# First pair of a two-layer graph kernel: aggregations between the two gathers' parts, the edge load ahead of the degree load, other orders

## The chip, the cores and the metric

One core of a Trainium2 chip. The metric is the device time of one execution in microseconds; of the kernel before, the median of 3 runs.

## The reference, cut to what matters

16 graphs of 512 nodes with 128 features. The first layer is a normalised graph convolution, the second a sum of a 17-tap convolution over the nodes and of messages weighted by a distance matrix, put through a gated unit. A layer norm follows each.

```
adj_hat = adj + eye(N);  d = sum(adj_hat, -1) ** -0.5
out0 = relu(((d[:, None] * adj_hat * d[None, :]) @ X) @ W.T + b)
x = layernorm(x + out0)
h = bn1(conv1d(x, conv1_w, 1 tap)); h = relu(h)
x_conv = relu(bn2(conv1d(h, conv2_w, 17 taps)) + x)
s = x @ w_se.T + b_se;  A = exp(-dist(s, s)) * mask            # mask is all ones
msg = relu(x @ w_msg.T + b_msg);  x_nmp = A @ msg
gi = concat(x_conv, x_nmp) @ w_ih.T + b_ih;  gh = x @ w_hh.T + b_hh
r, z = sigmoid(gi_r + gh_r), sigmoid(gi_z + gh_z);  n = tanh(gi_n + r * gh_n)
x = layernorm(x + (1 - z) * n + z * x)
```

In this kernel the second layer's distance matrix is multiplied by the adjacency with its self loops taken out again, as the model feeds it (the step is called mask).

## The kernel before, in words

The graphs are worked two at a time: eight pairs of two slots. Everything of a pair lies in SBUF, features on the partitions where products are made. The program is written engine by engine: TensorE, ScalarE (ACT), VectorE (DVE), GpSimd (POOL) and the DMA queue of SyncE (SP) each have a body(pair) that lists their steps in order, and semaphores link them. An engine executes its list in order; a step that waits holds back all that stand behind it. Nothing plans the order: it is the order in the text. The bodies are software pipelined: body(pair) holds the second layer of this pair and the first layer of the next. step(p, s) below means the step for pair p, slot s.

Steps that the change and the prediction speak of, by engine:

- SP: load_degrees (L273, adjN, 1 MB, waits for the previous degree step, since there is one buffer), load_edges (L278, adjT, 1 MB, waits for the mask of the previous pair in this slot, em_ok), restore_edges (L283, 256 KB, after the aggregation), load_nodes.
- ScalarE: degree (L655, row sums of adjN, four activations), exps (L761, exponentials of the distances from four PSUM banks, 128 x 2048), far_hi and mixed_hi (the high halves of the convolution's signals), weights_hi (L667, high halves of the weights), message_out, conv2_out (L771, xch), gather_out (L779, nmh), aggregate_out (L671), x1_norm.
- VectorE: mask (L1032, em times adjT), weights_lo (L1249, the remainders of the weights' halves), mixed_lo, scale_in (L909, the nodes times the inverse root of the degree), combine_near, combine_far and combine_mixed (L1043 to L1070, sums of the convolution's parts), xc_lo (L1072), nm_lo (L1078, the remainder of the gathered messages), first_layer_out, first_layer_sum and first_layer_norm (L920 to L938).
- POOL: degrees (L1315, inverse root of the row sums, L1313), add_self_loops (L1318, adds the identity to adjT once it has landed).
- TensorE: conv2 in five parts (L440), distance (L468), gather (L480, four products of messages and em), aggregate (L373, four products of adjT and the scaled nodes), aggregate_through (L380, times W), then the gates R, hidden N, Z and input N (gate, L491).

Products in fp32 are written as three: high by high, remainder by high, high by remainder (split3, L346). Gate R of a slot waits for xch, xcl, nmh and nml of that slot. distance(p, 1) waits for exps(p, 0), as both use the same four banks. aggregate(p, s) waits for loops_ok (POOL) and yd_ok (scale_in); aggregate_through waits for aggregate_out. In pair 0 the weights are still being made: conv2 part 4 waits for the remainders of C1 and C3, exps(0, 1) too.

```
L576                conv2(pair, 4, first)
L577                pe.wait_ge(exp_ok, after(pair, 1))
L578                gather(pair, 0)
```

## Time and profile before

| | |
|---|---|
| median of 3 runs | 435.34 us (434.63 to 435.43) |
| the profiled execution's own time | 435.29 us |
| its span | 433.5 us |
| granted TensorE clock | 0.998 of full speed |
| TensorE busy | 418.1 us, 96% of the span |
| VectorE, ScalarE, GpSimd busy | 353.3, 265.6, 145.3 us |
| DMA | 48.71 MB, mean 112 GB/s |

How to read it: the span is the time from the first to the last instruction of the profiled execution; its own time is 1.79 us more, for what lies around it. A row of the timeline gives the start, the duration, engine, line, operation, what it writes and reads, how many, and in brackets how long the engine had been idle before it and whose signal ended that. Ends of matmuls are modelled, so back-to-back products overlap in their records; the chain of waits shows them end to end. Line numbers are those of the kernel before.

### The profile page before, as it was taken

What the parts mean: (1) busy time and instruction counts of PE and PEld (TensorE: products, weight loads), DVE (VectorE), ACT (ScalarE), POOL (GpSimd) and SP (SyncE); (2) the same over time, 40 slices, a digit from 0 to 9 for tenths busy, and PEclk for the clock granted to TensorE, in tenths of its full rate; (3) what the DMA queues carried; (4) which work ended last, traced back from release to release, by engine and by line L of the source; (5) the groups of instructions that cost most, each with busy time, mean ns of one, the idle gap of its engine ahead of it and who ended that gap; (6) DMA issues with size and microseconds to landing.
All of it is one profiled execution on the core that took longest, in us unless ns stands there. A gap on an engine that the chain in (4) does not pass through costs nothing.

```text
span 433.5 us, 7032 instructions
## 1 busy us (share of the span) xinstructions
PE 418.1 (96%) x2333; PEld 323.4 (75%) x2333; DVE 353.3 (82%) x894; ACT 265.6 (61%) x538; POOL 145.3 (34%) x160
## 2 busy tenths in 40 slices
PE   7989989999999999999999999999999999999993
PEld 5858737897488956898478975899578984889673
DVE  2488977899679986899689987899878996799845
ACT  3278744765576845776556755768457746666434
POOL 1260142326142171424432271323523252421313
PEclk9999999999999999999999999999999999999999
DMA  8950544016330446107350255305361173000011
GB/s 298 355 174 2 192 124 147 25 57 235 103 119 25 151 141 192 52 1 240 105 166 24 98 194 135 110 2 192 119 183 41 14 273 87 17 2 2 2 50 48
DMA packets 42789, 48.71 MB, mean 112 GB/s; under 512 B 1664, under 2 KB 25856, under 8 KB 42624
## 3 DMA queue, kind: packets, MB, share of 16 engines
q1 hardware_dynamic: 42752, 48.25, 34.4%
q8 instruction: 19, 0.31, 0.3%
q14 instruction: 18, 0.15, 0.1%
HBM read 44.05 MB, written 4.19 MB: 111 GB/s over the span
## 4 chain that ended last, share of the span: by engine, by line
PE 86%; DVE 4%; DMA 3%; ACT 3%; POOL 1%; SPq 1%; issue 1%; DVEq 0%; ACTq 0%; POOLq 0%
PE ps L348 17%; PE ps L349 16%; PE ps L350 16%; PE ps L485 12%; PE ps L377 10%; PE ps L425 3%; PE ps L383 3%; DMA xT<-in_xT 2%; PE ps L561 2%; PE ps L405 2%; PE ps L478 1%; PE ps L435 1%; PE ps L367 1%; DMA adjT<-in_adjT 1%; DVE em L1036 1%; ACT w2h L669 1%
## 5 line engine op out<-in xcount | busy, mean ns | idle before, releaser
L1313 POOL TENSOR_TENSOR rstd<-rstd,neg_half 128x4 f32<-128x4 f32 x32 | 50.8, 1586 | 135.4 <-DVE rstd L907 133.4
L348 PE MATMUL ps<-sig_h,w2h 128*128 128x256 f32 x320 | 92.9, 290 | 0.8 <-issue 0.8
L349 PE MATMUL ps<-sig_l,w2h 128*128 128x256 f32 x320 | 90.8, 284 | 0.0
L350 PE MATMUL ps<-sig_h,w2l 128*128 128x256 f32 x320 | 90.7, 283 | 0.0
L348 PEld LDWEIGHTS ps<-sig_h,w2h 128*128 128x128 f32 x320 | 60.6, 189 | 4.3 <-issue 2.8
L349 PEld LDWEIGHTS ps<-sig_l,w2h 128*128 128x128 f32 x320 | 60.4, 189 | 0.3
L350 PEld LDWEIGHTS ps<-sig_h,w2l 128*128 128x128 f32 x320 | 60.4, 189 | 0.0
L485 PE MATMUL ps<-em,msg 128*128 128x512 f32 x128 | 57.4, 592 | 0.0
L377 PE MATMUL ps<-adjT,yd 128*128 128x512 f32 x112 | 49.6, 594 | 2.2 <-POOL adjT L1321 2.2
L1360 POOL TENSOR_TENSOR gate_tiles<-gate_tiles,x1T 128x512 f32<-128x512 f32 x16 | 23.8, 1490 | 61.8 <-DVE gate_tiles L1099 56.7
L377 PEld LDWEIGHTS ps<-adjT,yd 128*128 128x128 f32 x112 | 20.7, 189 | 30.0 <-issue 22.5
L769 ACT ACTIVATE em<-ps 128x2048 f32<-128x2048 f32 x16 | 30.0, 1875 | 17.7 <-PE ps L478 14.7
L485 PEld LDWEIGHTS ps<-em,msg 128*128 128x128 f32 x128 | 23.2, 190 | 23.5 <-issue 23.5
L776 ACT ACTIVATE xch<-gc 128x512 fp32r<-128x512 f32 x16 | 16.8, 1098 | 38.9 <-DVE gc L1069 38.9
L1036 DVE TENSOR_TENSOR em<-em,adjT 128x2048 f32<-128x2048 f32 x16 | 36.6, 2290 | 2.0 <-ACT em L769 2.0
L664 ACT ACTIVATE adjN<-adjN 128x513 f32<-128x513 f32 x60 | 36.9, 619 | 1.0 <-DMA adjN<-in_adjN 1.0
L1313 POOL TENSOR_TENSOR dinv<-deg,neg_half 128x4 f32<-128x4 f32 x16 | 20.0, 1249 | 46.0 <-ACT adjN L664 41.5
L643 ACT ACTIVATE xN<-xN,shift,rstd 128x128 f32<-128x128 f32 x62 | 25.6, 485 | 14.5 <-POOL shift L1327 14.5
L927 DVE SCALAR_TENSOR_TENSOR yd<-ps,dinv,b_rep 128x128 f32<-128x128 f32 x64 | 17.9, 342 | 19.0 <-PE ps L383 17.1
L643 ACT ACTIVATE mixed<-ps,shift,rstd 128x128 f32<-128x128 f32 x60 | 22.4, 466 | 1.1 <-POOL shift L1327 1.1
L348 PE MATMUL ps<-x1h,whhh 128*128 128x512 f32 (+1 forms) x49 | 21.7, 443 | 0.0
L1321 POOL TENSOR_TENSOR adjT<-adjT,first_weights 128x512 f32<-128x512 f32 x14 | 18.2, 1301 | 8.2 <-DMA adjT<-in_adjT 8.2
(168 smaller groups left out, 966.1 us busy)
## 6 DMA issues: line engine op xcount, KB each, us to landing
adjT<-in_adjT SPq DMA_DIRECT2D x15, 1024.0 KB, 5.5
adjN<-in_adjN SPq DMA_DIRECT2D x14, 1024.0 KB, 5.8
adjT<-in_adjT SPq DMA_DIRECT2D x18, 256.0 KB, 3.7
xN<-in_xN SPq DMA_DIRECT2D x16, 256.0 KB, 2.8
out<-mixed SPq DMA_DIRECT2D x15, 256.0 KB, 2.6
em<-in_w2T SPq DMA_DIRECT2D x1, 1088.0 KB, 10.5
adjN<-in_adjN SPq DMA_DIRECT2D x2, 512.0 KB, 3.9
gate_tiles<-in_staged SPq DMA_DIRECT2D x1, 576.0 KB, 10.1
```

The costliest lines, as they stand in the source:

```text
L348: nc.tensor.matmul(o, wh, parts[0], start=start, stop=False)
L349: nc.tensor.matmul(o, wh, parts[1], start=False, stop=False)
L350: return nc.tensor.matmul(o, wl, parts[0], start=False, stop=stop)
L377: mm = nc.tensor.matmul(bank(ADJ_BANK[s]), yd[s][:, mb, :], adjT[s][:, mb, :], start=mb == 0, stop=mb == NB - 1)
L485: mm = nc.tensor.matmul(bank(GATHER_BANK[s]), msg[:, s, b, 0:D], em[s][:, b, :], start=b == 0, stop=b == NB - 1)
L643: i = nc.scalar.activation(out_[:, b, :], src[:, b, :], ACT.Identity, bias=sh[:, b:b + 1], scale=rs[:, b:b + 1])
L664: i = nc.scalar.activation(adjN[:, b, :], adjN[:, b, :], ACT.Copy, accum_out=deg[s][:, b:b + 1])
L769: nc.scalar.activation(em[s].rearrange("p a b -> p (a b)"), ps[:, 4:8, :].rearrange("p a b -> p (a b)"), ACT.Exp, scale=2.0).then_inc(exp_ ...
L1036: nc.vector.tensor_tensor(em[s], em[s], adjT[s][:], ALU.mult).then_inc(em_ok, 1)
L1313: nc.gpsimd.tensor_tensor(out_, src, neg_half[:, 0:out_.shape[1]], ALU.pow).then_inc(done, 1)
L1321: nc.gpsimd.tensor_tensor(self_loops[s], self_loops[s], ident.unsqueeze(1).to_broadcast([P, NB, P]), ALU.add).then_inc(loops_ok, 1)
L1360: nc.gpsimd.tensor_tensor(kept[s], kept_factor[s], x1T[par][s], ALU.mult).then_inc(kept_ok, 1)
```

## The change

All of it is in pair 0 (first); the other pairs' lists stay as they are. TensorE: aggregate(1, 0) follows gather(0, 0), then half of gather(0, 1), aggregate_through(1, 0), aggregate(1, 1), the other half of the gather, aggregate_through(1, 1). SP: load_edges(1, 0) ahead of load_degrees(1, 1). ScalarE: the two mixed_hi ahead of exps(0, 0), and the gates' high halves ahead of degree(1, 1). VectorE: C1's remainder ahead of mask(0, 0), both combine_mixed ahead of the gates' remainders, and each nm_lo behind one first-layer norm.

```diff
@@ sync, body @@
-                    load_degrees(pair + 1, 1, True)
-                    load_edges(pair + 1, 0, True)
+                    if first:
+                        load_edges(1, 0, True)
+                        load_degrees(1, 1, True)
+                    else:
+                        load_degrees(pair + 1, 1, True)
+                        load_edges(pair + 1, 0, True)
@@ tensor @@
-            def gather(pair, s):
+            def gather(pair, s, start=0, stop=NB):
...
-                for b in range(NB):
+                for b in range(start, stop):
                     mm = nc.tensor.matmul(bank(GATHER_BANK[s]), msg[:, s, b, 0:D], em[s][:, b, :], start=b == 0, stop=b == NB - 1)
-                mm.then_inc(nm_mm, 1)
+                if stop == NB:
+                    mm.then_inc(nm_mm, 1)
@@ tensor, body @@
                 gather(pair, 0)
-                if not last:
-                    aggregate(pair + 1, 0)
-                    aggregate(pair + 1, 1)
-                    aggregate_through(pair + 1, 0)
-                gather(pair, 1)
-                if not last:
-                    aggregate_through(pair + 1, 1)
+                if first:
+                    aggregate(1, 0)
+                    gather(0, 1, 0, NB // 2)
+                    aggregate_through(1, 0)
+                    aggregate(1, 1)
+                    gather(0, 1, NB // 2)
+                    aggregate_through(1, 1)
+                else:
...
@@ scalar, body @@
                     far_hi(0, 1, True)
-                    exps(0, 0, True)
                     mixed_hi(0, 0, True)
                     mixed_hi(0, 1, True)
+                    exps(0, 0, True)
                     degree(1, 0)
...
-                if not last:
-                    degree(pair + 1, 1)
                 if first:
                     act.wait_ge(staged_in, 16)
                     weights_hi(CONV2_WEIGHTS, GATE_WEIGHTS)
+                if not last:
+                    degree(pair + 1, 1)
@@ vector, body @@
+                    weights_lo(up_to("A3"), up_to("C1"))
                     mask(0, 0)
-                    weights_lo(up_to("A3"), CONV2_WEIGHTS)
+                    weights_lo(up_to("C1"), CONV2_WEIGHTS)
...
                 combine_mixed(pair, 0)
+                combine_mixed(pair, 1)
                 if first:
                     weights_lo(CONV2_WEIGHTS, GATE_WEIGHTS)
-                combine_mixed(pair, 1)
...
-                nm_lo(pair, 0)
+                if not first:
+                    nm_lo(pair, 0)
                 if not last:
                     first_layer_out(pair + 1, 0)
                     first_layer_sum(pair + 1, 0)
                     first_layer_norm(pair + 1, 0)
-                nm_lo(pair, 1)
+                if first:
+                    nm_lo(0, 0)
+                else:
+                    nm_lo(pair, 1)
                 if not last:
                     first_layer_out(pair + 1, 1)
                     first_layer_sum(pair + 1, 1)
                     first_layer_norm(pair + 1, 1)
+                if first:
+                    nm_lo(0, 1)
```

TensorE, pair 0, from the gathers to the first gate product, before (em with msg is a gather, adjT with yd an aggregation, first_weights with xT an aggregate_through; the digit is the slot; an x4 is one step's four products):

```order
L485 MATMUL ps<-em,msg 128x512 x4
L377 MATMUL ps<-adjT0,yd0 128x512 x4
L377 MATMUL ps<-adjT1,yd1 128x512 x4
L383 MATMUL ps<-first_weights,xT0 128x128 x4
L485 MATMUL ps<-em,msg 128x512 x4
L383 MATMUL ps<-first_weights,xT1 128x128 x4
L348 MATMUL ps<-x1h_0,whhh 128x512
```

The same place in the changed kernel (its lines stand 4 further down here):

```order
L489 MATMUL ps<-em,msg 128x512 x4
L381 MATMUL ps<-adjT0,yd0 128x512 x4
L489 MATMUL ps<-em,msg 128x512 x2
L387 MATMUL ps<-first_weights,xT0 128x128 x4
L381 MATMUL ps<-adjT1,yd1 128x512 x4
L489 MATMUL ps<-em,msg 128x512 x2
L387 MATMUL ps<-first_weights,xT1 128x128 x4
L352 MATMUL ps<-x1h_0,whhh 128x512
```

The second gather is cut in two, and the aggregation of slot 1 moved from its place behind that of slot 0 to between the halves.

VectorE, from the second mask of pair 0 to the remainder nml0, before:

```order
L1036 TENSOR_TENSOR em<-em,adjT1 128x2048
L1067 SCALAR_TENSOR_TENSOR gc<-ps,bn_fac,gc 128x512
L1069 TENSOR_TENSOR gc<-gc,gate_tiles 128x512
L1252 SCALAR_TENSOR_TENSOR wihl<-gate_tiles,wihh 128x768
L1252 SCALAR_TENSOR_TENSOR whhl<-gate_tiles,whhh 128x384
L1067 SCALAR_TENSOR_TENSOR gc<-ps,bn_fac,gc 128x512
L1069 TENSOR_TENSOR gc<-gc,gate_tiles 128x512
L918 TENSOR_TENSOR yd1<-xN1,dinv1 128x512
L1075 SCALAR_TENSOR_TENSOR xcl0<-gc,xch0 128x512
L1075 SCALAR_TENSOR_TENSOR xcl1<-gc,xch1 128x512
L1080 TENSOR_TENSOR nml0<-ps,nmh0 128x512
L927 SCALAR_TENSOR_TENSOR yd0<-ps,dinv0,b0_rep 128x128 x4
```

and in the changed kernel, from the second combine_mixed on:

```order
L1082 TENSOR_TENSOR gc<-gc,gate_tiles 128x512
L1272 SCALAR_TENSOR_TENSOR wihl<-gate_tiles,wihh 128x768
L1272 SCALAR_TENSOR_TENSOR whhl<-gate_tiles,whhh 128x384
L931 TENSOR_TENSOR yd1<-xN1,dinv1 128x512
L1088 SCALAR_TENSOR_TENSOR xcl0<-gc,xch0 128x512
L1088 SCALAR_TENSOR_TENSOR xcl1<-gc,xch1 128x512
L940 SCALAR_TENSOR_TENSOR yd0<-ps,dinv0,b0_rep 128x128 x4
L947 SCALAR_TENSOR_TENSOR xN0<-yd0,xN0 128x512
L914 BN_STATS stats0<-xN0 128x6 x4
L917 BN_AGGR mv0<-stats0 128x2 x4
L920 TENSOR_SCALAR rstd0<-mv0 128x4
L921 TENSOR_SCALAR shift0<-mv0 128x4
```

The two gate remainders (wihl, whhl) moved behind the second combine_mixed, and the remainder nml0 moved behind the whole norm of the next pair's slot 0.

ScalarE, from the last two conv2 weights to the end of degree(1, 1), in the changed kernel:

```order
L682 ACTIVATE w2h<-em 128x512 x2
L711 ACTIVATE sig_h<-far0 128x264
L711 ACTIVATE sig_h<-far1 128x264
L711 ACTIVATE sig_h<-mixed0 128x528
L711 ACTIVATE sig_h<-mixed1 128x528
L782 ACTIVATE em<-ps 128x2048
L677 ACTIVATE adjN,deg0<-adjN 128x513 x4
L782 ACTIVATE em<-ps 128x2048
L747 ACTIVATE msg<-msg 128x4x128 x2
L682 ACTIVATE wihh<-gate_tiles 128x768
L682 ACTIVATE whhh<-gate_tiles 128x384
L677 ACTIVATE adjN,deg1<-adjN 128x513 x4
```

Before, the first exponential stood ahead of the two mixed signals, and degree(1, 1) ahead of wihh and whhh.

## Rows read from the trace of the kernel before

**Rows 1.** The page's chain that ended last, share of the span by engine.

```profile
PE 86%; DVE 4%; DMA 3%; ACT 3%; POOL 1%; SPq 1%; issue 1%; DVEq 0%; ACTq 0%; POOLq 0%
```

**Rows 2.** TensorE's waits from 70 us to the end: us in total, times, longest.

```profile
PE ps L547 <- POOL gate_tiles L1360: 0.7, 1, 0.7
```

**Rows 3.** The chain of waits, in order of time: start us, us, what.

```profile
54.14 5.35 DMA adjT<-in_adjT
...
61.09 3.70 PE ps L377 x8
...
65.68 3.44 PE ps L485 x8
...
70.00 0.24 PE ps L348
```

**Rows 4.** Timeline of TensorE, 40 to 60 us: start us, us, what.

```profile
44.18 0.51 PE L478 MATMUL ps<-nmh,dL 32*128 32x512 f32 x4
45.20 0.36 PE L348 MATMUL ps<-sig_h,w2h 128*128 128x256 f32 x1 [0.51 <-issue]
...
51.63 3.60 PE L485 MATMUL ps<-em,msg 128*128 128x512 f32 x8
56.68 3.70 PE L377 MATMUL ps<-adjT,yd 128*128 128x512 f32 x8 [1.45 <-POOL adjT L1321]
```

**Rows 5.** Timeline of ScalarE, 36 to 72 us.

```profile
41.33 1.89 ACT L769 ACTIVATE em<-ps 128x2048 f32<-128x2048 f32 x1 [1.19 <-DVE w2l L1252]
43.11 1.17 ACT L698 ACTIVATE sig_h<-mixed 128x528 fp32r<-128x528 f32 x2
...
52.48 0.63 ACT L664 ACTIVATE adjN<-adjN 128x513 f32<-128x513 f32 x1 [0.96 <-DMA adjN<-in_adjN]
...
59.33 2.09 ACT L776 ACTIVATE xch<-gc 128x512 fp32r<-128x512 f32 x2 [3.14 <-DVE gc L1069]
...
61.81 0.57 ACT L673 ACTIVATE xT<-ps 128x512 f32<-128x512 f32 x1
```

**Rows 6.** Timeline of VectorE, 36 to 72 us.

```profile
45.02 2.29 DVE L1036 TENSOR_TENSOR em<-em,adjT 128x2048 f32<-128x2048 f32 x1
47.22 1.29 DVE L1252 SCALAR_TENSOR_TENSOR w2l<-em,w2h 128x512 fp32r<-128x512 f32 x2
48.43 0.68 DVE L918 TENSOR_TENSOR yd<-xN,dinv 128x512 f32<-128x512 f32 x1
...
51.81 2.30 DVE L1036 TENSOR_TENSOR em<-em,adjT 128x2048 f32<-128x2048 f32 x1
...
60.47 2.37 DVE L1075 SCALAR_TENSOR_TENSOR xcl<-gc,xch 128x512 fp32r<-128x512 f32 x2 [0.57 <-ACT xch L776]
...
65.80 1.12 DVE L927 SCALAR_TENSOR_TENSOR yd<-ps,dinv,b_rep 128x128 f32<-128x128 f32 x4 [2.36 <-PE ps L383]
...
69.78 0.69 DVE L1080 TENSOR_TENSOR nml<-ps,nmh 128x512 fp32r<-128x512 f32 x1 [0.49 <-ACT nmh L781]
```

**Rows 7.** Timelines of SP and, last row, of POOL, 40 to 60 us.

```profile
46.75 0.37 SPq L276 DMA_DIRECT2D adjN<-in_adjN  x1
47.33 7.18 SPq L281 DMA_DIRECT2D adjT<-in_adjT  x2
...
55.12 1.50 POOL L1321 TENSOR_TENSOR adjT<-adjT,first_weights 128x512 f32<-128x512 f32 x1 [6.94 <-DMA adjT<-in_adjT]
```

**Rows 8.** Timelines of POOL (two rows) and VectorE (two), pair 1.

```profile
94.45 1.01 POOL L1313 TENSOR_TENSOR dinv<-deg,neg_half 128x4 f32<-128x4 f32 x1 [3.54 <-ACT adjN L664]
100.66 3.05 POOL L1313 TENSOR_TENSOR rstd<-rstd,neg_half 128x4 f32<-128x4 f32 x1 [5.20 <-DVE rstd L907]
...
100.56 2.29 DVE L1036 TENSOR_TENSOR em<-em,adjT 128x2048 f32<-128x2048 f32 x1
...
109.10 1.77 DVE L918 TENSOR_TENSOR yd<-xN,dinv 128x512 f32<-128x512 f32 x1 [0.91 <-POOL dinv L1313]
```

**Rows 9.** The page's DMA issues: engine, count, KB each, us to landing.

```profile
em<-in_w2T SPq DMA_DIRECT2D x1, 1088.0 KB, 10.5
```

More of the change, by code:

```diff
@@ L578, in body @@
                 gather(pair, 0)
-                if not last:
-                    aggregate(pair + 1, 0)
-                    aggregate(pair + 1, 1)
-                    aggregate_through(pair + 1, 0)
-                gather(pair, 1)
-                if not last:
-                    aggregate_through(pair + 1, 1)
+                if first:
[7 more added lines that the diff above has]
+                    if not last:
+                        aggregate(pair + 1, 0)
+                        aggregate(pair + 1, 1)
+                        aggregate_through(pair + 1, 0)
+                    gather(pair, 1)
+                    if not last:
+                        aggregate_through(pair + 1, 1)
                 if first:
@@ L821, in body @@
                     weights_hi(CONV2_WEIGHTS, GATE_WEIGHTS)
+                if not last:
+                    degree(pair + 1, 1)
                 conv2_out(pair, 0, first)
```

## The prediction

> **What bounds the kernel now.** I read the chain of waits first. TensorE makes up 86% of the chain that ended last [rows 1], so the other engines matter only where TensorE stands still for them. The list of TensorE's waits then says where: from 70 us to the end it waited once for another engine, 0.7 us in the tail [rows 2]. A microsecond won before the first gate of pair 0 is therefore not eaten by a later wait of TensorE, as the trace stands, and a microsecond lost there is lost for good. The edit touches pair 0 only, so the whole question is when the first gate product of pair 0 starts. Today that is at 70.00 us [rows 3].
>
> The chain shows why: the transfer of the second edge matrix starts at 54.14 and takes 5.35 us, POOL adds the self loops, aggregate(1, 1) starts at 61.09, then come aggregate_through(1, 0), gather(0, 1) at 65.68 (3.44 us) and aggregate_through(1, 1), and the gates at 70.00 [rows 3]. The timeline of TensorE shows two holes, 1.45 us ahead of aggregate(1, 0) and 0.71 us ahead of aggregate(1, 1) (started 61.09, where the first aggregation's 3.60 us after 56.68 would have let it start at about 60.3) [rows 3, 4]. The convolution ends where gather(0, 0) starts, at 51.63 [rows 4]. From there the two gathers (3.44 each), two aggregations (3.44 each, 3.60 to 3.70 after a hole) and two aggregate_throughs (70.00 less 65.68 less 3.44 is 0.88 each) are 15.5 us of work: without holes the gates would start at 67.2. At most 2.8 us is to be had.
>
> **Part 1: exps(0, 0) behind mixed_hi, on ScalarE.** Today exps(0, 0) runs from 41.33 to about 43.1 and the two mixed_hi follow, 1.17 us together [rows 5]. Turned round, the first mixed_hi waits for VectorE's mixed signals and both end near 43.2; exps(0, 0) then ends at about 45.0, 1.9 us later than now. Two things wait for it. distance(0, 1) needs it: it starts at 44.18 now [rows 4] and then at about 45.05. It takes 0.5 us, and conv2 part 3, which starts at 45.20 now (it waits for mixed_lo, which end where mask(0, 0) starts, 45.02) [rows 4, 6], starts at 45.55. Parts 3 and 4 take 6.43 us now, from 45.20 to 51.63, of which I put 0.1 down to part 4's wait for the remainders of C1 and C3 (ready at 48.5 [rows 6]; at 48.0 in the new order): the convolution ends at about 51.85, **0.2 us later**. mask(0, 0) needs it too: VectorE is busy until then with mixed_lo, which end at 44.45, 0.6 us sooner than today, and one C remainder (0.65 us, half of the 1.29) [rows 6]. The mask runs from 45.05 to 47.3, as today. degree(1, 0) follows exps, and ends at 47.45 instead of 46.75, where it releases SP today [rows 7]. POOL's inverse root takes 1.0 us alone [rows 8] and has a remainder on VectorE beside it until 47.95; scale_in(1, 0) waits for it until 48.95, where it starts at 48.43 today [rows 6]. So combine_near, combine_far and mask(0, 1) come 0.5 us later: the mask runs from 52.35 to 54.6 (51.81 now) [rows 6], and the second edge load is issued at 54.65 instead of 54.14.
>
> **Part 2: edges (1, 0) ahead of the degree load (1, 1), on SP.** Today the degree load is issued at 46.75 and the edge load at 47.33; they land at 52.48 (ScalarE's wait for adjN ends) and 55.12 (POOL's wait for adjT ends) [rows 5, 7]. The pair thus takes 8.35 us from its first issue, the first of it 5.7. Turned round, the first issue waits for mask(0, 0), 47.35; the second waits for degree(1, 0), 47.45, which is no loss. The edges land at 53.0, the degree rows at **55.7, 3.2 us later than now**.
>
> The edges at 53.0 would let POOL add its self loops by 54.5 (1.50 us [rows 7]). But mask(0, 1) is then running on VectorE with two operands in SBUF. The trace has that meeting: a POOL inverse root that starts 0.1 us after a mask takes 3.05 us, one beside an operation with a PSUM operand takes 1.01 [rows 8]; so it waited the mask out. I let POOL wait until 54.6 and add 1.5: the loops are there at 56.1, and aggregate(1, 0) starts at 56.15 instead of 56.68, 0.8 us after gather(0, 0) (55.35). The Trainium skill, SBUF — State Buffer, "Who interferes with whom", has this as a rule against the change: a VectorE instruction with two SBUF inputs and a GpSimd instruction that reads SBUF exclude each other, and the one issued second is blocked. The 3.05 us agree. Without the rule aggregate(1, 0) would start at 55.35, but ScalarE's 61.3 of part 3 would still hold the gates at 68.2.
>
> **Part 3: what the late degree rows hold up.** On ScalarE both gate halves now stand ahead of degree(1, 1), so these two conversions fall into the wait for the rows, 3.2 us longer than today's 0.96, and cost nothing. degree(1, 1) runs from 55.7 to 58.2 (2.5 us, as degree(1, 0), from the end of mixed_hi at 44.2 to SP's issue at 46.75 [rows 5, 7]). Behind it are queued xch(0, 0), xch(0, 1), gather_out(0, 0) and aggregate_out(1, 0): from 59.33 to 61.81 for the first three and 0.57 for the last [rows 5], so 3.05 us, and aggregate_through(1, 0) can start at **61.3**. VectorE must have done both combine_mixed by 58.2 for that: they end at about 58.0, as the weights' remainders no longer stand between them. Their cover is thin, 0.2 us.
>
> On TensorE: aggregate(1, 0) 56.15 to 59.75, first half of gather(0, 1) 1.72, to 61.45, aggregate_through(1, 0) to 62.35. The split itself costs nothing: same 4 products, no new wait. aggregate(1, 1) needs the second edges (54.65 plus 5.35, landed 60.0 [rows 3]), the self loops and scale_in(1, 1). POOL takes the inverse root first (58.25, held by a remainder to 58.8, done about 60.0), then the loops, 60.05 to 61.55. scale_in(1, 1) meets that addition: the same step one pair later took 1.77 us [rows 8], against 0.68 for scale_in(1, 0) [rows 6], so it ends near 61.9. Both are in time for 62.35. Then 3.44 (to 65.8), 1.72 (67.5), 0.88: the gates could start at 68.4.
>
> **Part 4: the remainder of the gathered messages behind the first norm.** Gate R waits for nm_lo(0, 0), which now follows first_layer_out, sum and norm (1, 0). VectorE: scale_in ends 61.9, the two xc_lo take 2.1 (to 64.0; 2.37 today with their collision [rows 6]), the first-layer steps of 65.80 to 69.29 today (0.49 us ahead of nm_lo's 69.78), 3.5 us, start then, since aggregate_through(1, 0) is done at 62.35, and end at 67.5; nm_lo 0.65: **68.2**. It nearly ties with TensorE's 68.4. Further on VectorE reaches the gates' work later behind gate R than today, since nm_lo(0, 0) at 0.65 us now lies close ahead of the second norm. Between 0 and 0.65 us could be lost by that; I take nothing, as TensorE has no wait on VectorE in this stretch today [rows 2]. If that cover is gone, the late one is x1_lo(1, 0), which conv1(1, 0) waits for.
>
> **Sum.** Gates at 68.4 to 68.5 instead of 70.00: 1.5 us won. The parts: +0.2 for the later convolution, -0.65 for the first hole (1.45 to 0.8), -0.7 for the second, and about -0.35 for a second pipeline start and small gaps (51.63, 15.5 of work and holes of 2.2 make 69.3, not 70.00; half of that difference I take to go with the second hole). The profiled execution took 435.29 us, the median of the runs is 435.34, so they stand alike: **433.8 us**. About 0.2% (0.87 us) is what a measurement of this kernel tells from no change.
>
> The unknown is the landing of the degree rows. Lower end: they land 5.7 us after their issue as a first transfer does, at 53.15. Then ScalarE and VectorE hold nothing and TensorE is held by the self loops alone: 68.4, or 67.4 if those are early too, which is the first rival. Upper end: the worst landing in the trace, 10.5 us for the taps [rows 9], which is the slower rival. I take 55.7 because the same two transfers in the other order are the nearest rows. The Trainium skill, DMA: Bandwidth & Descriptors, "Anatomy of one DMA", gives about 2.0 us fixed plus bytes over 436 GB/s for a transfer from GpSimd's queue. An estimate by it would have 2 MB landed 6.8 us after the first issue, at 54.2, and the gates near 68.4 all the same, or 67.4 with early self loops: 1.6 to 2.6 us won. The trace's 5.35 and 8.35 us are longer than that.
>
> **Rivals.**
> - More is won. The exclusion costs POOL nothing in this place, or the degree rows land before 54.5. Then TensorE runs on from 51.85 with 15.5 us of work, gates at 67.4: 2.6 us won, 432.7 us. For it: the edges are there at 53.0, well ahead of 55.35. Against: the 3.05 us row. 14%.
> - Nothing to tell. VectorE becomes the bound in front of gate R: scale_in(1, 1), both xc_lo, the whole norm and only then nm_lo(0, 0). The tie has no slack, so an inverse root that is held longer (0.9 us by a weights' remainder), or a combine_mixed that meets the self-loop addition and so delays xch, goes straight to gate R. 0.7 to 1.5 us later, gates at 69.1 to 69.9: 434.5 to 435.3 us. For it: three POOL operations in this stretch stand beside VectorE operations with two SBUF operands. Against: ScalarE's and VectorE's chains here were added up from rows that hold such meetings. 20%, a quarter of it still faster by over 0.2%.
> - Slower. The degree load, second in the queue, lands much later because a third load (edges 1, 1) joins it, as the taps did with 10.5 us [rows 9]. From 47.45 that is 57.95; if its bytes go mixed with those of the third load, up to 2.65 us (8.35 less 5.7) come on top, 60.6. Past 57.2 the gain is gone; past 58.1 the kernel is slower by over 0.2%, since degree(1, 1) and all of part 3 behind it move with the landing. In the middle, at 59.3, the gates start at 72.05: 437.4 us. For it: three 1 MB loads within 7.3 us. Against: the third is issued when the second has a microsecond left. 8%.
> - The change does not do what it says: the edge load is issued no sooner than now since it waits for mask(0, 0) just as before (47.33). That much is certain; only the place in the queue changes, and that is what part 2 counts.
>
> **Chances.** Forecast 58%, more won 14%, nothing to tell 20%, slower 8%. Faster by over 0.2%: 0.77; within: 0.15; slower: 0.08. The range goes from the first rival's 432.8 to 434.9, in the middle of the second's.
>
> **What the new profile would show.** Right: conv2 ends near 51.9; aggregate(1, 0) starts near 56.15, released by POOL; degree(1, 1) starts near 55.7, released by the transfer; aggregate_through(1, 0) near 61.45, with ScalarE ready at 61.3; gate R near 68.4; no new wait of TensorE after it. Wrong: degree rows landing after 57, gate R released by nml, self loops at 54.5, or TensorE waits in the gates of pair 0 or in pair 1 that today are not there.

## The result, and the profile after

The changed kernel takes 433.09 us (median of 5 runs, 433.01 to 433.33) against 435.34 us before, a ratio of 0.9951 [0.9935, 0.9966] (the ratios are estimated from all runs of a set, so they are not quite the quotients of the medians). A second set of 12 runs of the same code, taken beside 31 of the kernel before, gave 433.23 against 435.09 us: 0.9959 [0.9945, 0.9972], so 1.8 us won, between 1.2 and 2.4. The forecast was 433.8, that is 1.5 us won. The profiled execution took 433.19 us, with a span of 431.4.

First TensorE, from the first gather to the first gate product of pair 0. It answers to [rows 4]; the columns are those of the timelines before.

```profile
51.37 3.60 PE L489 MATMUL ps<-em,msg 128*128 128x512 f32 x8
55.24 3.70 PE L381 MATMUL ps<-adjT,yd 128*128 128x512 f32 x8 [0.27 <-POOL adjT L1341]
58.78 1.88 PE L489 MATMUL ps<-em,msg 128*128 128x512 f32 x4
60.69 1.16 PE L387 MATMUL ps<-first_weights,xT 128*128 128x128 f32 x8
61.69 3.60 PE L381 MATMUL ps<-adjT,yd 128*128 128x512 f32 x8
65.12 1.88 PE L489 MATMUL ps<-em,msg 128*128 128x512 f32 x4
...
67.65 0.48 PE L352 MATMUL ps<-x1h,whhh 128*128 128x512 f32 x1
```

Of the two holes of [rows 4] and [rows 3], 1.45 and 0.71 us, one of 0.27 is left, ahead of aggregate(1, 0). Between the first half of the gather and aggregate_through(1, 0) some 0.2 us more are lost: the half takes 1.72 us and so ends at 60.5, the step starts at 60.69. (In the second profile of the same code, same_after, it starts at 61.65, 1.73 us after the half: nothing is lost there.) aggregate(1, 1) follows with no bracket at all. Gate R starts at 67.65 in this view, 69.76 before.

ScalarE, the answer to [rows 5]:

```profile
36.08 0.55 ACT L733 ACTIVATE gate_tiles<-ps,bn_fac 128x256 f32<-128x256 f32 x1
...
41.42 1.34 ACT L711 ACTIVATE sig_h<-mixed 128x528 fp32r<-128x528 f32 x2 [1.82 <-DVE mixed L978]
...
55.11 0.63 ACT L677 ACTIVATE adjN<-adjN 128x513 f32<-128x513 f32 x1 [3.50 <-DMA adjN<-in_adjN]
...
57.58 2.11 ACT L789 ACTIVATE xch<-gc 128x512 fp32r<-128x512 f32 x2
59.59 0.57 ACT L794 ACTIVATE nmh<-ps 128x512 fp32r<-128x512 f32 x1
60.07 0.57 ACT L686 ACTIVATE xT<-ps 128x512 f32<-128x512 f32 x1
```

The two mixed signals wait 1.82 us for VectorE and then run ahead of the exponential. The late degree rows show as a wait of 3.50 us, ended by the transfer at 55.11. Then the queue runs without a gap, xch at 57.58, gather_out 59.59, aggregate_out 60.07, and its 0.57 us release aggregate_through(1, 0) at 60.69.

VectorE and POOL, the answers to [rows 6] and [rows 7]:

```profile
51.74 2.32 DVE L1049 TENSOR_TENSOR em<-em,adjT 128x2048 f32<-128x2048 f32 x1
...
58.91 0.69 DVE L931 TENSOR_TENSOR yd<-xN,dinv 128x512 f32<-128x512 f32 x1 [0.45 <-POOL dinv L1333]
59.52 3.02 DVE L1088 SCALAR_TENSOR_TENSOR xcl<-gc,xch 128x512 fp32r<-128x512 f32 x2
...
65.84 0.68 DVE L1093 TENSOR_TENSOR nml<-ps,nmh 128x512 fp32r<-128x512 f32 x1
```

```profile
52.43 2.76 POOL L1341 TENSOR_TENSOR adjT<-adjT,first_weights 128x512 f32<-128x512 f32 x1 [4.11 <-DMA adjT<-in_adjT]
57.75 1.12 POOL L1333 TENSOR_TENSOR dinv<-deg,neg_half 128x4 f32<-128x4 f32 x1 [2.56 <-ACT adjN L677]
59.31 1.42 POOL L1341 TENSOR_TENSOR adjT<-adjT,first_weights 128x512 f32<-128x512 f32 x1 [0.43 <-DMA adjT<-in_adjT]
```

The self-loop addition of slot 0 is released by the transfer at 52.43, in the middle of the mask (51.74 and 2.32 us long), and its record is 2.76 us long where it was 1.50: it ends 1.1 us behind the mask. SP's part, the loads turned round, with the third load at 54.09:

```profile
46.87 0.37 SPq L281 DMA_DIRECT2D adjT<-in_adjT  x1
47.29 0.51 SPq L276 DMA_DIRECT2D adjN<-in_adjN  x1
54.09 0.37 SPq L281 DMA_DIRECT2D adjT<-in_adjT  x1
```

**How the traces are compared.** The ScalarE row at 36.08 is the b2 copy, a step shortly ahead of the place where the two programs part (ScalarE's next steps, up to the far signals 2.8 us later, are still the same); the kernel before has it at 36.61. So 0.53 us of what the profiles differ by lies in code that is the same in both. I therefore give times from that copy on. To gate R it is 33.15 us before and 31.57 after, 1.58 us less. From gate R to the end it is 363.74 and 363.75. Across all 14 traces of this study that last number lies between 363.57 and 363.87: whatever happens ahead of gate R of pair 0 arrives at the end unchanged.

The single holes are less steady than the time to gate R. An unedited copy of the kernel before (the run same) has these two aggregations:

```profile
55.90 3.70 PE L377 MATMUL ps<-adjT,yd 128*128 128x512 f32 x8 [0.81 <-POOL adjT L1321]
60.90 3.70 PE L377 MATMUL ps<-adjT,yd 128*128 128x512 f32 x8 [1.30 <-POOL adjT L1321]
```

Its holes are 0.81 and 1.30 us instead of 1.45 and 0.71. Behind the b2 copy the first aggregation starts 0.66 us sooner than in the first profile, the second at 24.41 instead of 24.48, and gate R at 33.09 instead of 33.15. So in the old order what is won ahead of aggregate(1, 0) is lost again ahead of aggregate(1, 1), which waits for its own self loops.

### The profile page after: what moved, and what is told of

It is laid out like the page before. It is cut to its first block, busy times and chain, and to the rows that moved or that the text cites. A ratio compares the mean times of both kernels' runs of the same rounds, so it can differ in the third digit from the quotient of the medians.

```text
span 431.4 us, 7033 instructions
## 1 busy us (share of the span) xinstructions
PE 418.1 (97%) x2333; PEld 323.6 (75%) x2333; DVE 352.6 (82%) x894; ACT 265.5 (62%) x538; POOL 145.8 (34%) x160
## 4 chain that ended last, share of the span: by engine, by line
PE 88%; DMA 4%; ACT 3%; DVE 2%; SPq 1%; POOL 1%; issue 1%; ACTq 0%; POOLq 0%; DVEq 0%
PE ps L352 17%; PE ps L353 16%; PE ps L354 16%; PE ps L489 12%; PE ps L381 11%; DMA adjT<-in_adjT 4%; PE ps L429 3%; PE ps L387 3%; PE ps L409 2%; PE ps L566 2%; PE ps L482 1%; PE ps L439 1%; ACT w2h L682 1%; PE ps L371 1%; POOL adjT L1341 1%; PE ps L395 1%
## 5 line engine op out<-in xcount | busy, mean ns | idle before, releaser
L931 DVE TENSOR_TENSOR yd<-xN,dinv 128x512 f32<-128x512 f32 x14 | 16.1, 1147 | 6.8 <-POOL dinv L1333 6.8
```

## The experiments

Of each, the time from the b2 copy to gate R comes from its one profile; the medians are of 5 to 12 runs (3 in the first row) and the ratio is to the kernel before on the same chip.

| kernel | b2 copy at | to gather(0, 0) | to gate R | median us | ratio to before |
|---|---|---|---|---|---|
| before | 36.61 | 15.02 | 33.15 | 435.34 | |
| same | 36.49 | 15.00 | 33.09 | 435.06 | 0.9997 [0.9982, 1.0012] |
| changed | 36.08 | 15.29 | 31.57 | 433.09 | 0.9951 [0.9935, 0.9966] |
| same_after | 37.25 | 15.24 | 31.36 | 433.23 | 0.9959 [0.9945, 0.9972] |
| pe_alone | 37.95 | 15.02 | 32.79 | 434.83 | 0.9989 [0.9975, 1.0003] |
| swap_alone | 38.08 | 15.02 | 37.32 | 440.59 | 1.0118 [1.0095, 1.0141] |
| no_swap | 36.67 | 15.30 | 32.67 | 434.36 | 0.9986 [0.9972, 1.0000] |
| no_pe_order | 36.15 | 15.28 | 33.62 | 435.52 | 1.0013 [0.9994, 1.0031] |
| combine_late | 36.94 | 15.27 | 32.53 | 434.59 | 0.9992 [0.9977, 1.0007] |
| halves_late | 36.41 | 15.30 | 32.49 | 434.53 | 0.9996 [0.9982, 1.0009] |
| exps_first | 37.31 | 15.01 | 31.88 | 433.74 | 0.9972 [0.9959, 0.9986] |
| nm_early | 35.90 | 15.30 | 31.36 | 433.51 | 0.9962 [0.9950, 0.9974] |
| psum_mask | 37.53 | 15.27 | 31.50 | 433.76 | 0.9970 [0.9955, 0.9985] |
| fuller | 36.42 | 14.82 | 30.61 | 432.53 | 0.9945 [0.9925, 0.9965] |

**The opening: same and same_after.** The opening is what lies ahead of the b2 copy. The runs are the two kernels themselves, unedited.

> The kernel before once more, for its opening. Theory 1 (of the 2.25 us won, 0.5 lie ahead of the changed code, in the first transfers, and come and go from execution to execution): this copy's executions spread over more than 0.5 us, and in some the b2 copy of pair 0 on ScalarE starts near 36.1 us as in the changed kernel, not 36.6; the median stays within 0.5 us of 435.3. Theory 2 (the edit itself moves the opening, for instance by where its code lies): all executions of this copy keep the late opening, 36.6, and none is below 434.5.

> The changed kernel once more, beside the same runs of the kernel before. From the b2 copy of pair 0 to gate R is 31.6 us, 1.6 less than before, as in its first profile; that part is the change's. Theory 1 (the opening comes and goes): its median over many runs is 1.5 to 1.8 us below that of the kernel before. Theory 2 (the opening belongs to the edit): 2.1 to 2.4 us below, and the b2 copy near 36.1 again.

The same code had its b2 copy at 36.08 and at 37.25 us, and the kernel before at 36.61 and 36.49; over all traces it lies between 35.90 and 38.08. So the opening of the same code moves by over a microsecond from execution to execution, and the 0.53 us of the first pair of profiles need not be the change's. The 37.25 decides this; same does not by itself, as its one profile shows the late opening and none of its runs is below 434.80, which was the second theory's sign. Nor do the medians: the copy of the changed kernel is 1.86 us below its companions, between the 1.5 to 1.8 of the one theory and the 2.1 to 2.4 of the other, and its interval, 1.2 to 2.4, holds both. The stretch from the b2 copy to gate R gives 1.6 to 1.8 us. What in the first transfers moves it was not looked into; whether swap_alone's 38.08 has anything of the edit in it stays open.

**The loads: no_swap and swap_alone.** The first puts the loads back in the changed kernel, the second turns them round in the kernel before.

```diff
+                    load_degrees(pair + 1, 1, True)
+                    load_edges(pair + 1, 0, True)
-                    if first:
-                        load_edges(1, 0, True)
-                        load_degrees(1, 1, True)
...
```

> The changed kernel, the degree load (1, 1) ahead of the edge load (1, 0) again, as before. Theory (two thin holes traded for one): the degree rows land near 52, xch starts when the combines end, near 57.1, aggregate(1, 0) starts about 1.4 us later than in the changed kernel (near 56.6), and the gates near 68.9: 1.0 us slower than the changed kernel, 434.1. Rival (the order of the loads is worth nothing once the gather is split): within 0.3 us of the changed kernel.

> The kernel before with only the two loads turned round. Theory: the degree rows land 3.2 us later, near 55.7; degree(1, 1) holds the gate halves on ScalarE, these hold their remainders on VectorE, and those hold combine_mixed(0, 1), xch and scale_in(1, 1): aggregate(1, 1) starts near 63 instead of 61.1 and the gates near 71.8 instead of 70.0, 1.8 us slower than before, 437.1. Rival (earlier edges win by themselves): 0.5 to 1 us faster than before, 434.5.

no_swap is as expected: 32.67 us to gate R, 1.1 more than the changed kernel's, and 1.1 us in the medians. TensorE's hole ahead of the first aggregation is back:

```profile
57.23 3.70 PE L377 MATMUL ps<-adjT,yd 128*128 128x512 f32 x8 [1.67 <-POOL adjT L1337]
```

swap_alone has the sign, but three times the size, 5.5 us in the medians. In its profile 1.5 us are the opening; 4.2 lie between the b2 copy and gate R. The median of its six runs is thus 1.3 us above what the stretch explains; one profile does not tell whether the opening is late in all of them. ScalarE waits for the degree rows, and the gate halves, their remainders, combine_mixed(0, 1) and scale_in(1, 1) queue up behind them just as the theory said:

```profile
57.10 0.63 ACT L668 ACTIVATE adjN<-adjN 128x513 f32<-128x513 f32 x1 [4.11 <-DMA adjN<-in_adjN]
...
59.57 0.83 ACT L673 ACTIVATE wihh<-gate_tiles 128x768 fp32r<-128x768 f32 x1
```

```profile
60.43 0.96 DVE L1256 SCALAR_TENSOR_TENSOR wihl<-gate_tiles,wihh 128x768 fp32r<-128x768 f32 x1 [3.16 <-ACT wihh L673]
61.30 1.62 DVE L1256 SCALAR_TENSOR_TENSOR whhl<-gate_tiles,whhh 128x384 fp32r<-128x384 f32 x1
62.84 0.74 DVE L1071 SCALAR_TENSOR_TENSOR gc<-ps,bn_fac,gc 128x512 f32<-128x512 f32 x1
...
64.22 0.69 DVE L922 TENSOR_TENSOR yd<-xN,dinv 128x512 f32<-128x512 f32 x1
```

```profile
56.77 3.70 PE L381 MATMUL ps<-adjT,yd 128*128 128x512 f32 x8
65.06 5.37 PE L381 MATMUL ps<-adjT,yd 128*128 128x512 f32 x8 [4.59 <-DVE yd L922]
...
75.40 0.48 PE L352 MATMUL ps<-x1h,whhh 128*128 128x512 f32 x1
```

aggregate(1, 1) starts 26.98 us behind the b2 copy, where the kernel before has 24.48: 2.5 us late, where 1.9 had been expected. The expectation had left out that the second remainder meets POOL's self-loop addition (60.85, 1.65 us long): it takes 1.62 us, in the kernel before 0.55. Then comes a thing that I had not counted at all. The 8 records of that aggregation take 5.37 us, where those of [rows 3] take 3.70. The windows (span and busy times of the engines, then the granted clock) show why:

```profile
60.00:65.00 5.00, 0.47 (x2) 0.00 (x0) 4.45 (x5) 1.47 (x3) 2.42 (x2) 1.00 0.22 57
65.00:67.00 2.00, 1.94 (x3) 0.82 (x4) 1.53 (x2) 2.00 (x4) 0.00 (x0) 0.70 0.00 0
67.00:70.30 3.30, 3.30 (x7) 1.43 (x6) 1.11 (x2) 0.39 (x1) 0.00 (x0) 0.66 0.00 0
70.30:75.00 4.70, 4.70 (x21) 2.79 (x20) 3.31 (x15) 0.81 (x2) 0.07 (x1) 1.00 0.45 125
```

TensorE had stood still for 4.59 us. From 65.0 to 70.3 us its granted clock was 0.70 and 0.66 in the mean, that is the 1.2 GHz level for a good part of it, and 1.00 again from 70.3. The holes of the kernel before in this stretch, at most 1.45 us, have no such echo. So 2.5 and 1.7 us make up the 4.2.

**TensorE's order: no_pe_order and pe_alone.** The first puts the old list back in the changed kernel, the second puts the new list in the kernel before.

```diff
-                if first:
-                    aggregate(1, 0)
-                    gather(0, 1, 0, NB // 2)
-                    aggregate_through(1, 0)
-                    aggregate(1, 1)
-                    gather(0, 1, NB // 2)
-                    aggregate_through(1, 1)
-                else:
...
+                if not last:
+                    aggregate(pair + 1, 0)
+                    aggregate(pair + 1, 1)
+                    aggregate_through(pair + 1, 0)
+                gather(pair, 1)
+                if not last:
+                    aggregate_through(pair + 1, 1)
```

> The changed kernel, with TensorE's list of pair 0 as before: both aggregations, aggregate_through(1, 0), whole gather, aggregate_through(1, 1). Theory: aggregate(1, 1) waits for the self loops at about 60.8 with a hole of 1.9 us behind aggregate(1, 0), nothing else moves, the gates start near 69.6: 1.7 us slower than the changed kernel, 434.8. Rival (the split is what costs, or is worth nothing): within 0.3 us of the changed kernel or faster.

> The kernel before with TensorE's new list of pair 0 alone. Theory: the first hole stays (1.4 us, self loops), the first half of the gather fills part of the second; aggregate_through(1, 0) then waits for ScalarE (xch, from 59.3, then gather_out and aggregate_out) until 62.3, 0.3 us; gate R 32.5 us behind the b2 copy against 33.1, 0.65 us faster than before, 434.4. Rival (TensorE's order brings all of the gain): 31.5 us.

```profile
60.83 3.70 PE L381 MATMUL ps<-adjT,yd 128*128 128x512 f32 x8 [1.84 <-POOL adjT L1333]
...
69.77 0.47 PE L352 MATMUL ps<-x1h,whhh 128*128 128x512 f32 x1
```

The hole of 1.84 us is the expected 1.9, and to gate R it is 33.62, 2.05 more than the changed kernel, where 1.7 had been expected. The last 0.3 us stand ahead of gate R itself: aggregate_through(1, 1) starts at 68.69, and 0.81 us later, as in the kernel before, would be 69.5. VectorE has the reason:

```profile
68.94 0.68 DVE L1085 TENSOR_TENSOR nml<-ps,nmh 128x512 fp32r<-128x512 f32 x1
```

nm_lo(0, 0), now behind the first norm, ends at 69.62, and gate R needs it. The view names no releaser for this gap, so that is read from the times. But it is the mechanism of the second rival, at a price of 0.3 us. The other way round, the new list alone is worth 0.3 us, not the 0.65 expected:

```profile
58.00 3.70 PE L377 MATMUL ps<-adjT,yd 128*128 128x512 f32 x8 [1.43 <-POOL adjT L1330]
...
63.78 1.16 PE L383 MATMUL ps<-first_weights,xT 128*128 128x128 f32 x8 [0.36 <-ACT xT L682]
```

The first hole is as in the first profile, 1.43, and aggregate_through(1, 0) waits 0.36 us for ScalarE (0.3 expected). It starts 25.83 us behind the b2 copy, where 25.7 had been expected, and from it to gate R the steps take 6.96 us, where I had reckoned 6.8. The cut is not what costs: the second half of the gather takes 1.72 us, half of 3.44. It is aggregate_through(1, 0), which takes 1.00 us to the next step's start behind its wait (63.78 to 64.78) and 0.89 in the old order. The median, 0.9989 [0.9975, 1.0003], cannot tell it from none.

**ScalarE's and VectorE's moves: combine_late, halves_late, exps_first, nm_early.** Each puts back one of the orders in the changed kernel.

```diff
@@ combine_late @@
                 combine_mixed(pair, 0)
-                combine_mixed(pair, 1)
                 if first:
                     weights_lo(CONV2_WEIGHTS, GATE_WEIGHTS)
+                combine_mixed(pair, 1)
@@ halves_late @@
+                if not last:
+                    degree(pair + 1, 1)
                 if first:
                     act.wait_ge(staged_in, 16)
                     weights_hi(CONV2_WEIGHTS, GATE_WEIGHTS)
-                if not last:
-                    degree(pair + 1, 1)
@@ exps_first @@
+                    exps(0, 0, True)
                     mixed_hi(0, 0, True)
                     mixed_hi(0, 1, True)
-                    exps(0, 0, True)
@@ nm_early @@
+                nm_lo(pair, 0)
                 if not last:
                     first_layer_out(pair + 1, 0)
...
```

> The changed kernel, with the gates' weight remainders between the two combine_mixed again. Theory (ScalarE's queue holds aggregate_through(1, 0)): the second combine ends 1.4 us later, near 58.5, xch starts there instead of at 57.6, aggregate_out and aggregate_through(1, 0) and all behind them 0.9 us later: gate R 32.5 us behind the b2 copy, 0.9 us slower than the changed kernel. Rival (TensorE has its own work then): within 0.3 us.

> The changed kernel, with degree(1, 1) ahead of the gates' two high halves on ScalarE again. Theory (the late degree rows are harmless only because all other work of ScalarE is done while it waits for them): the two conversions, 1.3 us, fall behind degree(1, 1), xch starts 1.3 us later, aggregate_through(1, 0) 1.1 us later, gate R 32.6 us behind the b2 copy, 1.1 us above the changed kernel, 434.4 us. Rival (this move is cosmetic): within 0.3 us of the changed kernel.

The two agree with their theory: 32.53 and 32.49 us to gate R, 1.0 and 0.9 us more than the changed kernel's first profile, 1.4 and 1.3 in the medians. In both TensorE waits for aggregate_out, and not for its own work:

```profile
62.51 1.16 PE L387 MATMUL ps<-first_weights,xT 128*128 128x128 f32 x8 [0.98 <-ACT xT L686]
```

```profile
61.94 1.16 PE L387 MATMUL ps<-first_weights,xT 128*128 128x128 f32 x8 [0.97 <-ACT xT L686]
```

> The changed kernel, with exps(0, 0) ahead of the two mixed_hi on ScalarE again. Theory: distance(0, 1) no longer waits 1.0 us, but conv2 part 3 then waits for mixed_lo, so the convolution ends 0.2 us sooner; degree(1, 0) is not sooner than 0.1 us; mask(0, 0) waits behind mixed_lo. In all b2 copy to gate R 31.4 to 31.6 us, the changed kernel less 0 to 0.2 us. Rival (this order is what brings the gain): 0.5 us or more slower than the changed kernel.

This one missed: 31.88 us to gate R, 0.3 to 0.5 us more than the changed kernel, not less. The convolution did end sooner, by 0.23 to 0.28 us (15.01). But mask(0, 0) starts 9.00 us behind the b2 copy instead of 8.47, as mixed_lo and C1's remainder stand ahead of it and wait for ScalarE in turn; the edge load is issued 11.31 instead of 10.79 us behind the copy, the degree rows land at 19.35 instead of 19.03, and ScalarE's queue hands that on:

```profile
62.23 1.16 PE L387 MATMUL ps<-first_weights,xT 128*128 128x128 f32 x8 [0.44 <-ACT xT L686]
```

So this order is worth 0.3 to 0.5 us of the 1.6, by way of the load, not by way of the convolution, which it makes later.

> The changed kernel, with the remainders of the gathered messages ahead of the first-layer norms again. Theory (the move costs and brings nothing to gate R, as TensorE is the late one there): b2 copy to gate R 31.6 us, within 0.3 us of the changed kernel. Rival (the move was needed, since nm_lo(0, 0) waits for xch and gather_out anyway and would push first_layer_out, x1 and the transposes of pair 1): same gate R, but a wait of TensorE in the gates of pair 0 and a median 0.5 us or more above the changed kernel.

31.36 us to gate R, no wait of TensorE from there to 120 us, and a median of 433.51, within the interval of the changed kernel's. The remainders' move is worth nothing here; in no_pe_order, as told above, it costs 0.3 us.

The seventh reordering of the change, C1's remainder ahead of mask(0, 0), was not put back by itself, and of the seven only the loads and TensorE's order were tried alone.

**VectorE and POOL: psum_mask.** The second operand of mask(0, 1) is a PSUM bank here. Slot 1 of the first pair is then not masked, and its result is not the reference's; the kernel serves to time POOL only.

```diff
+                if pair == 0 and s == 1:
+                    dve.wait_ge(c2_mm, of_pair(0, 3, 5))
+                    for b in range(NB):
+                        i = nc.vector.tensor_tensor(em[s][:, b], em[s][:, b], part_bank(3, True), ALU.mult)
+                    i.then_inc(em_ok, 1)
+                    return
```

> The changed kernel, with mask(0, 1) done in four pieces whose second operand is a PSUM bank (the products of convolution part 3) instead of the adjacency in SBUF, so that slot 1 of the first pair is not masked but multiplied by something else. Theory (POOL's self-loop addition waits out a VectorE operation with two operands in SBUF): the addition of slot 0, 2.8 to 2.9 us in the changed kernel, takes 1.3 to 1.5 us, aggregate(1, 0) follows gather(0, 0) with no hole, and gate R comes 31.2 to 31.5 us behind the b2 copy (31.4 to 31.6 now), since ScalarE then holds aggregate_through(1, 0). Rival (the addition is slow there for another reason, such as the transfers that are landing): it keeps 2.8 us.

```profile
53.21 2.49 DVE L1052 TENSOR_TENSOR em<-em,ps 128x512 f32<-128x512 f32 x4
```

```profile
53.82 1.27 POOL L1347 TENSOR_TENSOR adjT<-adjT,first_weights 128x512 f32<-128x512 f32 x1 [4.04 <-DMA adjT<-in_adjT]
```

```profile
56.23 3.60 PE L381 MATMUL ps<-adjT,yd 128*128 128x512 f32 x8
...
62.07 1.16 PE L387 MATMUL ps<-first_weights,xT 128*128 128x128 f32 x8 [0.53 <-ACT xT L686]
```

The addition starts 0.6 us into VectorE's work as before, with the same transfers in flight, and takes 1.27 us. In the nine traces in which it starts during the mask with its operand in SBUF, 0.44 to 1.14 us after the mask's start, it is 2.29 to 2.98 us long and ends 1.11 to 1.14 us behind the mask in each. The edit also cuts VectorE's operation in four, and four pieces with an operand in SBUF were not tried; but the four follow each other in 2.49 us, the whole mask takes 2.32, so VectorE did not wait for POOL between them either. aggregate(1, 0) has no hole any more. So the operand in SBUF is what held POOL; the Trainium skill, SBUF — State Buffer, "Who interferes with whom", says the same, that the second to be issued of such a pair is blocked until the first is done. And the 0.3 us so saved reappear at once as a wait of 0.53 us for ScalarE's aggregate_out: 31.50 us to gate R, as in the changed kernel.

**A fuller version: fuller.** With aggregate_out(1, 0) ahead of gather_out(0, 0) on ScalarE, and on TensorE:

```diff
                 conv2(pair, 2, first)
+                if first:
+                    conv2(0, 3, True)
                 distance(pair, 1)
...
+                    gather(0, 1, 0, 2)
                     aggregate(1, 0)
-                    gather(0, 1, 0, NB // 2)
+                    gather(0, 1, 2, 3)
                     aggregate_through(1, 0)
                     aggregate(1, 1)
-                    gather(0, 1, NB // 2)
+                    gather(0, 1, 3)
                     aggregate_through(1, 1)
```

> The changed kernel with three more moves in pair 0: conv2 part 3 ahead of distance(0, 1), so that the wait for exps(0, 0) is filled; half of gather(0, 1) ahead of aggregate(1, 0), its third product behind it and the last behind aggregate(1, 1); aggregate_out(1, 0) ahead of gather_out(0, 0) on ScalarE. Theory (three small holes are left, 1.0, 0.3 and 0.2 us): the convolution ends 14.6 us behind the b2 copy (15.3 now), aggregate_through(1, 0) starts without a hole, gate R comes 30.4 us behind the b2 copy, 1.0 us less than now: 432.2 us. Rival (VectorE's chain with xc_lo, norm and nm_lo decides in front of gate R): 31.0 us or more, within 0.4 us of the changed kernel.

```profile
51.24 5.31 PE L489 MATMUL ps<-em,msg 128*128 128x512 f32 x12
...
60.69 1.15 PE L387 MATMUL ps<-first_weights,xT 128*128 128x128 f32 x8
...
65.97 1.15 PE L387 MATMUL ps<-first_weights,xT 128*128 128x128 f32 x8
67.03 0.47 PE L352 MATMUL ps<-x1h,whhh 128*128 128x512 f32 x1
```

30.61 us to gate R, 0.75 to 0.95 less than the changed kernel, and 432.53 us against 433.23 in the medians, ratio to before 0.9945 [0.9925, 0.9965]. Its interval and the changed kernel's overlap; the traces tell them apart, the medians by themselves do not. It is the fastest of the kernels here. The convolution's end improved by 0.45 us instead of 0.7. From the first gather to gate R no row of TensorE has a bracket, but it is not quite free of the others: its last step there starts at 65.97, just as ScalarE's aggregate_out(1, 1) is done (65.31 plus 0.60), and gate R follows 1.06 us later instead of 0.81, with nm_lo(0, 0) done at 66.88, 0.15 us ahead of it. Which of the two costs the 0.25 us was not tested.

## Why the prediction was right, and where a step missed

Set beside the b2 copy (36.61 us before, 36.08 after):

- **The later convolution**, +0.2 forecast: 15.02 to 15.29, +0.27. distance(0, 1) waits 0.97 us for the exponential, as said, and part 3 starts 0.44 us later behind the copy; parts 3 and 4 give 0.17 of it back (6.26 us for the two, 6.43 before).
- **The landings.** Degree rows forecast 3.2 us late, 19.1 us behind the copy: 19.03, and in same_after 18.82. The edge load is issued 10.79 us behind it (10.74 forecast). The pair of transfers behaved as in the other order, which was the largest unknown and the slower rival's ground; the third load did not hold it up.
- **POOL behind the mask.** Forecast: the loops are there 19.5 us behind the copy; they were at 19.1 (52.43 plus 2.76). The wait is as told; I took 1.50 us for the addition itself, where psum_mask has 1.27. That is 0.4 us of the first hole, 0.27 instead of 0.8. The rest is counting: the bracket starts at the record's end, 3.60 us after the gather's start, and I had 3.50.
- **aggregate_through(1, 0)**, forecast 24.8 us behind the copy, with ScalarE ready at 24.7: 24.6, released by ScalarE, which is ready 0.2 us after TensorE. In same_after (24.4) and nm_early the two tie, and the step starts 1.73 and 1.71 us after the half gather. ScalarE's queue is what bounds it all the same: when it is later, the step is (combine_late, halves_late), and when TensorE is sooner, nothing is won (psum_mask).
- **Gate R**: forecast 1.5 to 1.6 us sooner, measured 1.58 and, in same_after against same, 1.73. The way from there to the end, forecast unchanged: 363.74 and 363.75.
- **The sum is closer than its terms, and that is in part luck.** From gather(0, 0) to gate R the eight steps take 15.45 us if nothing is lost. Lost on top were 2.68 us before and 2.64 in same, 0.83 and 0.67 in the two profiles of the changed kernel: 1.85 to 1.97 us less, where the sum has 1.7. But it has them as 0.65 for the first hole, 0.7 for the second and 0.35 for small gaps. The first hole shrank by 1.18 us between the first two profiles and by 0.53 between the two copies, and the rest made up for it each time, as the old order hands a gain at the first hole on to the second. No row gave the 0.35: of the 0.7 us it is half of, 0.24 is the difference between two views of gate R's start (70.00 in the chain, 69.76 in the timeline).
- **The step that missed: the near tie of VectorE and TensorE in front of gate R.** Its first term, in part 3, is the inverse root of slot 1, "held by a remainder to 58.8, done about 60.0". It took 1.12 us, not 1.75, and was done 22.8 us behind the copy where 23.4 had been forecast: the two combine_mixed end 0.3 us sooner than forecast, so wihl's remainder was nearly over when it started. The second edges landed 0.4 us after it, so scale_in(1, 1) did not meet the addition as forecast ("ends near 61.9") but ran ahead of it, 0.69 us long, and xc_lo met it instead (3.02 us for the two, 2.37 before). nm_lo ended at 66.52, 30.4 us behind the copy where 31.6 had been forecast, and 1.1 us before gate R. In exps_first, where the collision came as forecast (scale_in(1, 1) took 1.77 us), nm_lo still ended at 30.9, 1.0 us before gate R. The tie that fed the second rival was not there; nm_early shows that the whole move is worth nothing in the changed kernel.
- **The range's other side.** The first rival was given two conditions, degree rows before 54.5 or no exclusion, and 67.4 for gate R. Neither came; and the second would not have been enough, as part 2 itself says (68.2, held by ScalarE) and psum_mask shows: no exclusion, and 31.50 us to gate R as before. (The range names the rival's time as 432.8 us, the rival itself 432.7.)

433.8 lies 0.6 to 0.7 us above the medians of 433.23 and 433.09. The base was 0.3 us high: 435.34 was the median of 3 runs, and larger sets gave 434.98 to 435.15. Another 0.1 to 0.2 us are what the stretch to gate R won beyond the forecast. The rest is smaller than the scatter of the opening.

## What to carry to other kernels

The moves cannot be priced one by one. Taking one of six back costs 0 to 2.1 us on the way to gate R, over 5 us in all for a gain of 1.6, and the turned loads alone cost 4.2: each of them moves the late place to where another move has already made room. So sum such a change along every queue that the delayed operand heads, not by adding up parts. And compare two profiles from a common step just ahead of the change, not from the start of the span: here a quarter of the apparent gain lay ahead of the first changed instruction. A single hole can differ by 0.6 us between two profiles of one code while the time to a later step differs by 0.06, so take two profiles before a hole is given a price. Where a transfer is deliberately made late, put the other work of the engine that waits for it ahead of the wait; that alone was worth 0.9 us here.

## What was not expected of the hardware

In swap_alone, after 4.59 us without work, TensorE's granted clock read 0.70 and 0.66 from 65.0 to 70.3 us, and eight records of an aggregation took 5.37 us, against 3.70 after the short waits of the kernel before; in this one trace the wait cost 1.7 us more than itself. After the waits of up to 1.84 us in this part of pair 0 nothing of the kind shows: in no_pe_order the aggregation after that one starts at 60.83 and the next step at 64.37, as after 0.71 us.

A short wait is not always harmless, though. In the openings of same and fuller the granted clock read 0.50, the 1.2 GHz level, from 12 to 14 us, soon after waits of only 1.85 and 1.92 us; the kernel before waits 1.82 us at the same place and keeps 1.00. This is same, the row behind the wait and the window:

```profile
10.07 1.12 PE L363 MATMUL ps<-yd,first_weights 128*128 128x512 f32 x2 [1.85 <-DVE yd L918]
```

```profile
12.00:14.00 2.00, 2.00 (x11) 2.00 (x11) 0.00 (x0) 1.73 (x6) 0.19 (x1) 0.50 0.59 144
```

So the length of one wait does not tell by itself whether the clock falls. The fall left no trace in the b2 copy, which stands at 36.49 us in same and at 36.61 in the kernel before.
